# A routed experts layer: rows that carry their slots and weights, outputs scattered to token order, and routing in five groups

## The diff under test

Routing works in five groups of 2, 3, 3, 4 and 4 tiles. The logits of all tiles are computed first, into five PSUM banks; the steps of the choice take a whole group at a time where the operation allows it, and ranks come from bf16 matmuls over the groups so far. The row that is written to a slot is 288 wide instead of 256: behind x stand the eight slots of the token, the eight weights, and the row number of the token in the output buffer. The shared expert is computed in the routing stage, and x plus its result is kept on chip (base).

The experts stage reads these extra 17 numbers of all 3072 slots at its start, works out a destination row and a weight for each slot, scales the output at eviction, and writes it by indirect DMA, one of 48 rows for each expert, into a buffer ordered by token and choice. Its loops are unrolled. The combining stage reads this buffer by plain DMA, 6 rows to a partition, and adds; half of the adds are on GpSimd. That buffer, 12288 rows of 256, is filled with zeros in the attention stage, ahead of the buffer of the second experts layer.

The diff, cut to its core (of removed lines few are shown, as they stand above):

```diff
+                for buf, first in ((x0buf, 1), (y0buf, 1), (x1buf, 1)):
+                    flat = buf[first:buf.shape[0], :].rearrange("(p a) d -> p (a d)", p=P)
+                    sp.dma_start(flat.rearrange("p (k z) -> p k z", z=ZC),
+                                 zero[:, :].unsqueeze(1).broadcast_to([P, flat.shape[1] // ZC, ZC])).then_inc(zero_out, 16)
...
+TILE_GROUPS = [(0, 2), (2, 5), (5, 8), (8, 12), (12, 16)]
+NGR = len(TILE_GROUPS)
+SLOTS_AT, WEIGHTS_AT, ID_AT = D, D + 8, D + 16
...
+def moe0_route(nc, core, t, base, xbuf):
...
+                def rank(n):
+                    first, last = TILE_GROUPS[n]
+                    w = size(n)
+                    pe.wait_ge(sel_ready, n + 1)
+                    pe.matmul(c_ps[n][:, 0:w * E0], m_ltb[:, :], selb[:, in_group(n), :], start=True, stop=False)
+                    for j in range(first):
+                        pe.matmul(c_ps[n][:, 0:w * E0], onesb[:, :], selb[:, j, :].unsqueeze(1).broadcast_to([P, w, E0]),
+                                  start=False, stop=False)
+                    for j in range(w - 1):
+                        mm = pe.matmul(c_ps[n][:, (j + 1) * E0:w * E0], onesb[:, :],
+                                       selb[:, first + j, :].unsqueeze(1).broadcast_to([P, w - 1 - j, E0]),
+                                       start=False, stop=(j == w - 2))
+                    mm.then_inc(ranked, 1)
+
+                def shared_up(n):
+                    if n >= 1:
+                        pe.wait_ge(ht_made, n)
+                    for out, w in ((gate_ps, wsg), (up_ps, wsu)):
                         for c in range(KC):
...
+                            mm = pe.matmul(out[0:F0, :], w[:, c, :], core.xT[:, c, n * 4 * P:(n + 1) * 4 * P],
+                                           start=(c == 0), stop=(c == KC - 1))
...
+
...
+                                           wsd[:, :], start=True, stop=True)
+                        mm.then_inc(o_made, 1)
+
+                pe.wait_ge(gate_in, 32)
+                for n in range(NGR):
+                    for k, tile in enumerate(range(*TILE_GROUPS[n])):
+                        for c in range(KC):
+                            mm = pe.matmul(c_ps[n][:, k * E0:(k + 1) * E0], core.xT[:, c, tile * P:(tile + 1) * P],
+                                           gw_sb[:, c, :], start=(c == 0), stop=(c == KC - 1))
+                    mm.then_inc(logits, 1)
+                pe.wait_ge(shared_in, 48)
+                rank(0)
+                for n in range(1, NGR):
+                    shared_up(n - 1)
+                    rank(n)
...
+                for n in range(NGR):
+                    act.wait_ge(logits, n + 1)
+                    act.activation(score[:, in_group(n), :], c_ps[n][:, 0:size(n) * E0].rearrange("p (t e) -> p t e", t=size(n)),
+                                   ACT.Sigmoid).then_inc(scored, 1)
+                for n in range(NGR):
+                    act.activation(ext[:, in_group(n), 0:D], core.x_tok[:, in_group(n), :], ACT.Copy).then_inc(x_kept, 1)
+                act.preload_act_table_set(SILU_SET)
...
+                def choose(n):
+                    g, first, w = in_group(n), TILE_GROUPS[n][0], size(n)
+                    v.wait_ge(scored, n + 1)
+                    link(v.tensor_tensor(biased[:, g, :], score[:, g, :], over(bias[:, :], n), ALU.add))
+                    e = E0 // GRP
+                    for k in range(w):
+                        for m in range(GRP):
+                            link.free(v.max(top2[:, k, m, :], biased[:, first + k, m * e:(m + 1) * e]))
...
+                    for k in range(w):
+                        link.free(v.match_replace(found[:, first + k, :], etop[:, k, :], biased[:, first + k, :], -DROP))
+                    v.wait_ge(v_chain, link.n)
+                    v.tensor_scalar(selb[:, g, :], found[:, g, :], -DROP, None, ALU.is_equal).then_inc(sel_ready, 1)
+                    link(v.tensor_scalar(sel[:, g, :], found[:, g, :], -DROP, None, ALU.is_equal))
...
+                def place(n):
+                    g, w = in_group(n), size(n)
...
+                    link(v.scalar_tensor_tensor(out=found[:, g, :], in0=counts, scalar=CAP - 0.5, in1=sel[:, g, :],
+                                                op0=ALU.is_lt, op1=ALU.mult))
+                    link(v.tensor_tensor(slot[:, g, :], counts, over(first_row[:, :], n), ALU.add))
+                    link(v.tensor_tensor(slot[:, g, :], slot[:, g, :], found[:, g, :], ALU.mult))
+                    for k in range(*TILE_GROUPS[n]):
+                        link.free(v.max(stop8[:, k, :], slot[:, k, :]))
+                    v.wait_ge(v_chain, link.n)
+                    link(v.tensor_scalar(far[:, g, :], stop8[:, g, :], 0.0, OUT_OF_RANGE, ALU.is_equal, ALU.mult))
+                    link(v.tensor_tensor(out_rows[:, g, :], stop8[:, g, :], far[:, g, :], ALU.add))
+                    each = lambda ap: ap.unsqueeze(2).broadcast_to([P, w, K0, E0])
+                    link(v.tensor_tensor(hit[:, 0:w, :, :], each(slot[:, g, :]),
+                                         ext[:, g, SLOTS_AT:SLOTS_AT + K0].unsqueeze(3).broadcast_to([P, w, K0, E0]), ALU.is_equal))
+                    link(v.tensor_tensor(hit[:, 0:w, :, :], hit[:, 0:w, :, :], each(weight[:, g, :]), ALU.mult))
+                    v.tensor_reduce(ext[:, g, WEIGHTS_AT:WEIGHTS_AT + K0], hit[:, 0:w, :, :], AX, ALU.add).then_inc(rows_ready, 1)
+
+                def shared_gate(n):
+                    v.wait_ge(silu_made, n + 1)
+                    v.tensor_tensor(ht[n % 2][:, :], sg[n % 2][:, :], up_ps[0:F0, :], ALU.mult).then_inc(ht_made, 1)
+
+                def shared_add(n):
+                    for j in range(2):
...
+                for n in range(NGR):
+                    choose(n)
+                    place(n)
+                    if n >= 1:
+                        shared_gate(n - 1)
+                        shared_add(n - 1)
 
             @block.gpsimd
...
+                pool.tensor_copy(m_ltb[:, :], core.m_lt[:, :]).then_inc(masks_ready, 1)
+                pool.tensor_copy(onesb[:, :], core.ones[:, :]).then_inc(masks_ready, 1)
+                pool.iota(id_i[:, :], pattern=[[P * K0, NT]], base=1, channel_multiplier=K0).then_inc(id_made, 1)
+                pool.memset(ext[:, :, D:XW], 0.0).then_inc(ext_zero, 1)
+                for tile in range(NT):
+                    n = [a <= tile < b for a, b in TILE_GROUPS].index(True)
+                    pool.wait_ge(rows_ready, n + 1)
+                    pool.wait_ge(x_kept, n + 1)
+                    for k in range(K0):
+                        pool.indirect_dma_start(xbuf, bass.IndirectOffsetOnAxis(ap=out_rows[:, tile, k:k + 1], axis=0),
+                                                ext[:, tile, :], None, bounds_check=SLOTS0,
+                                                oob_is_err=False).then_inc(sent, 16)
+                pool.wait_ge(sent, 16 * NT * K0)
 
 
...
+                load(0, 0)
+                sp.dma_start(meta[:, :, :], xbuf[1:SLOTS0 + 1, D:D + 17].rearrange("(e p) d -> p e d", p=CAP)).then_inc(meta_in, 16)
+                load(1, 1)
+                for n in range(2, NI):
+                    for j in range(2):
+                        sp.wait_ge(turned[j], n)
+                    sp.wait_ge(down_ready[U - 1], n)
+                    load(n, n % 2)
+
...
+                v.wait_ge(meta_in, 16)
+                mine = spread(own[:, :], [CAP, E0, 8])
+                link.free(v.tensor_tensor(cmp[0][:, :, :], meta[:, :, 0:8], mine, ALU.is_gt))
+                link.free(v.tensor_tensor(cmp[1][:, :, :], meta[:, :, 0:8], mine, ALU.is_equal))
+                link(v.tensor_scalar(far[:, :], meta[:, :, 16], 0.0, OUT_OF_RANGE, ALU.is_equal, ALU.mult))
+                link.free(v.tensor_reduce(rank[:, :], cmp[0][:, :, :], AX, ALU.add))
+                link.free(v.tensor_tensor(cmp[1][:, :, :], cmp[1][:, :, :], meta[:, :, 8:16], ALU.mult))
+                link(v.tensor_tensor(far[:, :], far[:, :], meta[:, :, 16], ALU.add))
+                v.tensor_tensor(dest[:, :], far[:, :], rank[:, :], ALU.add).then_inc(dest_ready, 1)
+                link(v.tensor_reduce(w_row[:, :], cmp[1][:, :, :], AX, ALU.add))
+                for i in range(NI // 2):
                     for h in H:
                         it = i * 2 + h
 
...
                         def evacuate(s):
                             v.wait_ge(down_ready[s], it + 2)
...
+                            if i >= 1:
+                                v.wait_ge(stored[h], i * 16 * U)
+                            e = it * U + s
+                            v.tensor_scalar(oo[h][:, s, :], o_ps[s % 2][0:CAP, 0:D], w_row[:, e:e + 1], None,
+                                            ALU.mult).then_inc(oo_ready[s], 1)
...
+Y_BUFS = 4
+RSTD = [(0, 4), (4, 8), (8, 12), (12, 15), (15, 16)]
...
+def moe0_combine(nc, core, base, ybuf):
...
+                for tile in range(NT):
```

(158 more changed lines are left out.)

324 lines of the change are left out of this document (57 added, 267 removed).

## The program it belongs to

```python
E, K, H, F = (64, 6, 256, 96)
G, KG = (8, 4)
SCALE = 2.5
CAP = 2 * (256 * K // E)          # 48 slots per expert
...
scores = jax.nn.sigmoid(logits)                     # logits = x @ gate_w
scores_b = scores + bias[None, :]
gs = scores_b.reshape(-1, G, E // G)
group_scores = jnp.sum(jax.lax.top_k(gs, 2)[0], axis=-1)
gidx = jax.lax.top_k(group_scores, KG)[1]           # 4 of 8 groups of experts
...
topk_ids = jax.lax.top_k(tmp, K)[1]                 # 6 experts of those groups
topk_w = jnp.take_along_axis(scores, topk_ids, axis=-1)
topk_w = topk_w / jnp.sum(topk_w, axis=-1, keepdims=True)   # then times SCALE
...
# each expert takes its first CAP tokens in token order, the rest are dropped
buf = jnp.zeros((E, CAP + 1, H), x.dtype).at[se, slot].set(x[tok])[:, :CAP]
h = jax.nn.silu(jnp.einsum('ech,ehf->ecf', buf, w_gate)) * jnp.einsum('ech,ehf->ecf', buf, w_up)
out = jnp.einsum('ecf,efh->ech', h, w_down)
gathered = out[se, jnp.minimum(pos, CAP - 1)] * valid[:, None]
y = segment_sum(gathered * w, tok)
shared = jax.nn.silu(x @ ws_gate) * (x @ ws_up) @ ws_down
x = layernorm(x + y + shared)
```

## The kernel as it stood

| | before |
|---|---|
| time of the profiled execution | 3657.97 us |
| its span in the profile | 3656.1 us |
| PE (TensorE matmul) busy | 2775.9 us, 76% |
| DVE (VectorE) busy | 1681.5 us, 46% |
| ACT (ScalarE) busy | 1165.7 us, 32% |
| POOL (GpSimd) busy | 844.2 us, 23% |
| mean granted TensorE clock | 0.818 of full speed |
| first command of moe0_route | at 708.07 us |
| first load of moe0_experts | at 890.75 us |
| first load of moe0_combine | at 1067.27 us |
| first load of the stage after it | at 1236.15 us |

### One profiled run, no edit

The page is one execution under the profiler, slowest core; times in us unless marked ns, Lnnn a source line. Parts: engine busy times, 40 slices in busy tenths (PEclk is TensorE's granted clock), DMA queues, the critical chain, the costliest instruction groups (busy, mean ns, idle before and its releaser), DMA issues. The chain is left out here.

```text
span 3656.1 us, 51772 instructions
## 1 busy us (share of the span) xinstructions
PE 2775.9 (76%) x15934; PEld 1873.1 (51%) x15936; DVE 1681.5 (46%) x4084; ACT 1165.7 (32%) x2910; POOL 844.2 (23%) x1074
## 2 busy tenths in 40 slices
PE   6276886522963487988979799797997978979976
PEld 3132333322642455657656586665766656645544
DVE  3396002574325346464464646545464464312226
ACT  3001663110001233433334334342343433643321
POOL 0300000163027132140311414123140321330026
PEclk9577997655555578989889899898988988999998
DMA  2980000001648311010100101011000011442222
GB/s 95 122 193 5 0 0 26 4 23 44 152 113 83 29 54 24 30 35 7 35 18 30 41 1 41 13 35 35 30 12 13 24 24 53 145 128 90 89 85 89
DMA packets 269916, 189.13 MB, mean 52 GB/s; under 512 B 123859, under 2 KB 241379, under 8 KB 269761
## 3 DMA queue, kind: packets, MB, share of 16 engines
q1 hardware_dynamic: 251140, 148.90, 15.6%
q0 software_dynamic: 15360, 31.94, 4.8%
q10 hardware_dynamic: 3264, 6.29, 1.5%
HBM read 127.56 MB, written 69.54 MB: 54 GB/s over the span
## 5 line engine op out<-in xcount | busy, mean ns | idle before, releaser
L1544 PE MATMUL h_pair<-xT,h_w 128*128 128x512 f32 x768 | 358.6, 618 | 12.3 <-DMA h_w<-in_L_attn_Wqkv 12.3
L2010 DVE SCALAR_TENSOR_TENSOR h_kq<-h_pair,l_taps,h_kq 128x1021 f32<-128x1021 f32 (+2 forms) x192 | 245.3, 1281 | 101.4 <-ACT h_kq L1780 96.8
L1994 POOL TENSOR_TENSOR h_temp<-h_temp,h_rms 128x512 f32<-128x512 f32 x64 | 66.5, 1039 | 884.1 <-ACT h_rms L1862 847.2
L1544 PEld LDWEIGHTS h_pair<-xT,h_w 128*128 128x128 f32 x768 | 151.9, 200 | 188.7 <-issue 183.3
L1571 PEld LDWEIGHTS h_pair<-ones,h_temp 128*128 128x128 f32 x1024 | 153.3, 238 | 28.5 <-ACT h_temp L1799 23.8
L1571 PE MATMUL h_pair<-ones,h_temp 128*128 128x1 f32 x1024 | 151.5, 282 | 17.2 <-ACT h_temp L1799 17.2
L1555 PE MATMUL h_pair<-h_w,xT 128*128 128x512 f32 x256 | 132.2, 664 | 16.1 <-DVE h_temp L2010 16.1
L482 PE MATMUL a_sc<-a_qs,a_ks 99*128 x384 | 106.1, 349 | 44.1 <-ACT x_tok L534 17.8
L1693 PE MATMUL h_pair<-h_wo,h_temp 128*128 128x256 f32 x512 | 129.4, 396 | 11.0 <-ACT h_temp L1869 11.0
L1578 PE MATMUL h_pair<-h_kq 128*128 128x256 f32 x512 | 135.7, 428 | 0.0
L2082 DVE SCALAR_TENSOR_TENSOR h_temp<-h_temp,l_gates,h_pair 128x128 f32<-128x128 f32 x224 | 62.9, 343 | 156.7 <-PE h_pair L1670 156.7
(11 more groups left out here) (454 smaller groups left out, 6520.8 us busy)
## 6 DMA issues: line engine op xcount, KB each, us to landing
h_de<-l_into SPq DMA_DIRECT2D x8, 2048.0 KB, 7.6
m_x<-a_zero SPq DMA_DIRECT2D x1, 12288.0 KB
x_xg<-m_x SPq DMA_DIRECT2D x96, 128.0 KB, 2.2
m_y<-x_yo SPq DMA_DIRECT2D x96, 128.0 KB
qk_parts<-a_parts SPq DMA_DIRECT2D x16, 384.0 KB, 3.5
a_qs<-qk_parts SPq DMA_DIRECT2D x12, 512.0 KB, 62.6
a_ks<-qk_parts ACTq DMA_DIRECT2D x12, 512.0 KB, 63.4
e_wg<-in_L_ffn_w_gate SPq DMA_DIRECT2D x16, 384.0 KB, 3.7
```

Of the source, the lines that this page charges most:

```text
L1544: mm = pe.matmul(to[:, a:a + 512], h_.w[:, ty, c, h * DK:(h + 1) * DK], core.xT[:, c, b * T + a:b * T + a + 512], start=(c == 0), stop=(c ...
L1994: pool.tensor_tensor(h_.og, h_.og, spread(h_.rms[:, :], [P, QH, P]), ALU.mult).then_inc(og_ready, 1)
L2010: step = v.scalar_tensor_tensor(out=to[:, d:T], in0=h_.pair[n][:, 0:T - d], scalar=tap(r, ty, h, k), in1=to[:, d:T], op0=ALU.mult, op1=ALU ...
```

## Timing with the edit

The edit saved 3.0% of the run time.

The changed kernel takes 3547.98 us (median of 4 runs, 3543.96 to 3552.54) against 3655.23 us for the kernel before, measured with it. The ratio is 0.9704, with a 95% interval of 0.9687 to 0.9721, so it is faster by 107 us. The profiled execution took 3543.96 us, the fastest of the four, and its span is 3542.2 us, 113.9 us under that of before.

A forecast was written before the change was run, and what follows sets the result against it. The prediction took the stages as serial, routing bound by GpSimd's indirect writes, combining by gathers and VectorE's sums, experts by TensorE: 3654.5 - 27 - 100 + 8 = 3535 us, range 3508 to 3570 us.

The forecast's parts named there:

- the three terms: Whole kernel: routing saves 27 us, combining saves 100 us, experts loses 8 us, each going whole into the end time.
- Combining, forecast as 100 us saved: Combining stage, 161 us before: gathers and weighted sums replaced by a plain read of 12.6 MB; 100 us saved.
- and VectorE's weighted sums behind them: Old combining stage: floor is 96 gathers, 93.2 us busy and 37.5 us idle, with VectorE's weighted sums behind; both go.
- I estimate 50 us of reading: New combining stage: plain read takes 50 us, VectorE's about 45 us hidden under it, plus 10 us start and tail.
- Routing, forecast as 27 us saved: Routing stage: batched groups keep VectorE ahead, so GpSimd's 96 indirect writes run back to back in 122 us; 27 us saved.
- The first write was to come 2 us later: Routing stage: first indirect write may start some 2 us later, since all logits and copies come first.
- Experts, forecast as 8 us lost: Experts stage head: VectorE waits for 3072 pieces of 68 bytes and works on them before its first copies; 8 us later.
- TensorE sets the pace as before: Experts stage after its head: TensorE sets the pace as before, with 64 indirect writes, 81 us, hidden in 160 us.
- The added fill of zeros: Attention stage: extra fill ends near 300 us, before that queue's next transfer is issued, and costs nothing.
- The strongest way to the other side: Experts stage: slow scattered writes and small reads, waits for output buffers, 176 to over 300 us; kernel 3665 us; slower 0.03.

## Afterwards

### Why the prediction was right, and what failed in it

The forecast was 3535 us with a range of 3508 to 3570 us; measured were 3548 us. The direction, the order of the three terms and the range held. The sum of terms was -119 us, and the stages of the profiled execution changed by -113.9 us. The rest of the distance lies outside the change: the forecast starts from 3654.5 us, and the profiled execution of the kernel before took 3658.0 us; the profiled execution of the changed kernel is 4 us under its median. In the traces of eight kernels of this study the part ahead of the experts layer ended anywhere from 701.4 to 708.1 us, and the part behind it took 2420 to 2429 us, mostly long where the other was short, so that their sum stayed within 3126 to 3130 us. What moves those isn't settled.

**The main cause of the gain is the combining stage**, which fell from 168.9 to 64.1 us, and it took two removals together. With the indirect gathers put back into the changed kernel, the stage took 170.1 us and the kernel 3651.1 us, the time of before (ratio 0.9997). With plain reads alone in the kernel before (in slot order, without the choice of rows by index), the kernel took 3633.3 us and the stage only 28.3 us less, 140.6 us; with the shared expert left out too, 3587.9 us and 99.9 us. The remaining 35.8 us down to 64.1 us came with three adds without weights, part of the summing on GpSimd, and the norm's powers taken four tiles at a time; these weren't parted.

**Combining, forecast as 100 us saved, measured 104.8 us.** The size was right, the reasoning was not. The step that takes the old stage's floor to be the 96 gathers, "and VectorE's weighted sums behind them", left out a limit: the shared expert, computed in series with the sums of the same two tiles, held the old stage at 140.6 us when the gathers were gone. The forecast was saved because the change moves the shared expert into routing, where it fits beside GpSimd's writes. The other failed step is "I estimate 50 us of reading" as the pace of the new stage, with about 45 us of VectorE's work hidden under it and nothing for the adds of GpSimd. The read isn't the limit: GpSimd's adds wait for it only before the first tile. VectorE is the limit: it is busy 37.9 of the 40 us between 1070 and 1110 us, waits for GpSimd only before the first tile, and is busy 52.2 us in the whole stage. Its pace is 3.14 us for most tiles, and GpSimd's adds beside it make it that slow:

```profile
1073.35 1.80 POOL L1120 TENSOR_TENSOR c_half<-c_rows 128x768 f32<-128x768 f32 x1 [1.34 <-DVE m_base L1160]
1073.70 0.18 DVE L1163 BATCH_NORM_AGGREGATE c_mv<-c_stats 128x2 f32<-128x6 f32 x1
1073.92 1.51 DVE L1158 TENSOR_TENSOR c_half<-c_half 128x256 f32<-128x256 f32 x1
1075.47 0.42 DVE L1159 TENSOR_TENSOR m_base<-m_base,c_half 128x256 f32<-128x256 f32 x1
1075.93 0.42 DVE L1160 TENSOR_TENSOR m_base<-m_base,c_half 128x256 f32<-128x256 f32 x1
1076.38 0.43 DVE L1162 BATCH_NORM_STATS2 c_stats<-m_base 128x6 f32<-128x256 f32 x1
1076.49 1.80 POOL L1120 TENSOR_TENSOR c_half<-c_rows 128x768 f32<-128x768 f32 x1 [1.34 <-DVE m_base L1160]
```

GpSimd's next add starts when VectorE has let go of its buffer (DVE m_base L1160), and VectorE's first add of a tile, 0.41 us where no such add runs, takes 1.51 us beside it and ends 0.3 us after it. Sixteen tiles at 3.14 us are 50 us, by luck the figure estimated for the reading: a wrong limit gave a right number.

**Routing, forecast as 27 us saved, measured 23.3 us.** The mechanism was right: VectorE's row numbers no longer hold up the writes. Two sizes were off. The first write was to come 2 us later and came 4.8 us later, 23.7 us after the first command instead of 18.9: TensorE computes the logits of all 16 tiles before the ranks of the first group, and VectorE idles 6.02 us for these. The 96 writes took 126 us instead of 122 us (152 us before), since some last 1.0 to 1.5 us rather than 0.97. What follows the last write shrank by 1.8 us, which the forecast did not have.

**Experts, forecast as 8 us lost, measured 14.1 us lost.** The head of the stage, from its first load to its first expert matmul, waits for the slots, weights and row numbers of all 3072 slots, which come in small pieces of 68 bytes. It grew by just 8.0 us, from 8.5 to 16.5 us, and with VectorE's first copies and products done ahead of the wait for the small pieces the stage took 183.3 us, 7.3 us less, and the kernel 3538.3 us in one run. The step that failed is the one by which TensorE sets the pace as before and the 64 indirect writes are hidden: they are hidden in the body (163.8 us against 164.3 us), but the end of the stage, from the last eviction to the next stage, grew by 6.6 us, from 3.8 to 10.4 us. Of the 10.4 us, 2.3 us pass until GpSimd has issued the last two writes, and some 3.6 us until the last has landed (the median of these writes); the old end held the landing of a plain store. The 4.5 us left are taken to be the price at the end of a stage that has issued many indirect DMAs, between the 2.2 us measured when 48 of them were added to the combining stage and the 6 to 7 us with 96; this was not tested in the experts stage itself. The combining stage shed that price at the same time: between its last operation and the first of the next stage lay a gap of 7.05 us before and 0.75 us now, which helped to keep the sum close. The forecast had neither.

**The added fill of zeros** was forecast to end near 300 us, ahead of the next transfer of that queue. The issue of the fills ended at 301.6 us, the next transfer followed at 337.1 us (335.1 us before), and routing began at 707.6 us (708.1 us before). No cost shows, though one of a few us would be lost in the spread of 7 us by which that moment moves from trace to trace.

**The strongest way to the other side**, an experts stage held up by slow scattered writes, didn't come: the body of the stage stayed the same.

### What to carry to other kernels

When the engine that sets a stage's pace is taken off the path, ask what the second limit is before crediting the whole idle time: here one limit stood at 169 us, the next at 141 us, the third at 100 us, and removing the first alone gave a quarter of the gain. Work that sits in series in one stage can be free in another whose pace is set by a different engine, as the shared expert was beside GpSimd's writes. When a second engine takes over half of a sum, look at how long the first one's operations take beside it: here one of VectorE's adds went from 0.41 to 1.51 us. And price the ends and the heads of stages, not only their bodies: 14 us were lost in a stage whose loop took as long as before.

### What the runs showed of the hardware

- An add of two SBUF tiles on VectorE (128x256, fp32) took 0.41 us with no add of GpSimd beside it and 1.51 us beside one (128x768, 1.80 us), of which it outlasted the end by 0.3 us; a statistics operation with one input, beside the same kind of add, kept its 0.43 us. The Trainium skill says in GPSIMD Engine Reference, Key points, that GpSimd shares its SBUF interfaces with VectorE and that they contend for VectorE's instructions with two SBUF inputs, among others. The trace agrees for these two. An operation with one input can be held as well: adding a constant to four numbers a partition took VectorE 1.26 us beside such an add, and to three numbers 0.16 us without one.
- 3072 pieces of 68 bytes, 204 KB in all, landed 9.6 us after their issue, behind 1.1 MB of weights issued just before on the same queue; the experts' loads of 192 KB in rows of 1 KB landed after 3.0 us at the median. The Trainium skill gives 512 bytes as the least transfer for full rate in DMA: Bandwidth & Descriptors, Specifications. The trace agrees in direction; where the limit lies is not shown here.
- In these traces the end of the combining stage grows with the indirect DMAs issued in it, though all have landed: between its last operation and the first of the next stage lay a gap of 0.75 us with none, 0.77 us with one, 2.18 us with 48, and 6.11 and 7.05 us with 96.
- An indirect write of 128 rows of 1 KB occupied GpSimd for 0.97 us and the next followed 0.30 us later; rows of 1152 bytes cost the same 0.97 us at the median, and 48 rows of 1 KB cost 0.88 us. At these sizes the price is nearly one for each instruction, not for each row.
- The 96 gathers landed 7.8 us after their issue at the median (2.9 to 14.6 us) where they read rows by slot, and 2.8 us (2.6 to 3.0 us) where they read the same number of rows in token order.
